# A table of routed rows, built by indirect DMA writes to DRAM instead of 0/1 products on TensorE

## The edit

The table now lies in DRAM (`slot_rows`, 128 x 38 rows of two floats: the row's index and its weight). SyncE first fills it with spare rows. VectorE works out for each of the 2 x 16 columns of tokens the place in the table, and GpSimd writes them with 32 indirect DMAs, 128 rows of 8 bytes each. SyncE waits for all of them, reads the table back four times by quarter (once for each block of 32 partitions) and once by lane, and loads the last expert once the piece rows are written. The products that filled the table (`fill_table`), those that picked the quarters (`pick_lanes`), the one-hot lanes that VectorE made for them and two copies on ScalarE are gone; `shared_down(2)` is no longer split, and `shared_down(3)` waits for nothing of the table.

```diff
+        slot_rows = nc.dram_tensor("slot_rows", (P * NSLOT, 2), F32, kind="Internal").ap()
...
-        slot_weight = router[:, 0:NSLOT]
+        slot_weight = router[:, 2 * NSLOT:3 * NSLOT]
+        by_lane = router[:, 0:2 * NSLOT].rearrange("p (i w) -> p i w", w=2)
+        by_piece = router[:, P:P + 8 * NSLOT].rearrange("p (q i w) -> p q i w", q=4, w=2)
...
-        row_in = rt(NT, 2 * NSLOT)
-        in_lane = rt(2, 4, P)
-        lanes = in_lane.rearrange("p a b c -> p (a b c)")
+        rows_of = rt(TOP * NT * 2).rearrange("p (k t w) -> p k t w", k=TOP, w=2)
+        weight = rows_of[:, :, :, 1]
+        place = rt(TOP, NT)
+        place_row = rt(TOP * NT).bitcast(U32).rearrange("p (k t) -> p k t", k=TOP)
+        spares = rt(2 * NSLOT).rearrange("p (i w) -> p i w", w=2)
...
+                if e == 1:
+                    sp.wait_ge(S["spares_set"], 1)
+                    sp.dma_start(slot_rows.rearrange("(p i) w -> p i w", p=P), spares).then_inc(S["spares_out"], 16)
             sp.wait_ge(S["down_mm"], 1)
             expert_load(LENT)
-            sp.wait_ge(S["routed"], 1)
+            sp.wait_ge(S["placed"], 16 * TOP * NT)
+            for j in range(4):
+                sp.dma_start(by_piece[j * QUARTER:(j + 1) * QUARTER],
+                             slot_rows.rearrange("(q c i) w -> c q i w", q=4, c=QUARTER)).then_inc(S["table_in"], 16)
+            sp.dma_start(by_lane, slot_rows.rearrange("(p i) w -> p i w", p=P)).then_inc(S["table_in"], 16)
+            sp.wait_ge(S["pieces_ready"], 1)
             expert_load(NE - 1)
...
-                if tb == B - 1 and t0 == 0:
-                    pe.wait_ge(S["pieces_ready"], 1)
-                elif tb and t0 == 0:
+                if 0 < tb < B - 1 and t0 == 0:
                     pe.wait_ge(S["acc_done"], tb)
...
-            def fill_table(c):
-                for n in range(4 * c, 4 * c + 4):
-                    pe.wait_ge(S["lane_ready"], n + 1)
-                    for j in range(4):
-                        mm = pe.matmul(ps7[:, 0:2 * NSLOT], in_lane[:, n % 2, j, :], row_in[:, 4 * (n % 4) + j, :],
-                                       start=(n + j == 0), stop=(n == 7 and j == 3), skip_group_check=True)
-                    mm.then_inc(S["table_mm"], 1)
-            def pick_lanes():
-                pe.wait_ge(S["pick_ready"], 5)
-                pe.wait_ge(S["routed"], 1)
-                for q in range(4):
-                    mm = pe.matmul(ps[:, 6, q * NSLOT:(q + 1) * NSLOT], pick[:, q, :], back, start=True, stop=True)
-                mm.then_inc(S["picked"], 1)
...
             shared_down(0)
             shared_up(2)
-            fill_table(0)
             shared_down(1)
             shared_up(3)
-            fill_table(1)
-            shared_down(2, 0, TT // 2)
-            pick_lanes()
-            shared_down(2, TT // 2, TT)
+            shared_down(2)
             shared_down(3)
...
-            act.wait_ge(S["table_mm"], 8)
-            act.activation(table, ps7[:, 0:NSLOT], ACT.Copy)
-            act.activation(slot_weight[:, :], ps7[:, NSLOT:2 * NSLOT], ACT.Copy).then_inc(S["table_out"], 1)
...
+            pool.wait_ge(S["spares_out"], 16)
+            for k in range(TOP):
+                pool.wait_ge(S["place_ready"], k + 1)
+                for t in range(NT):
+                    pool.indirect_dma_start(out=slot_rows, out_offset=bass.IndirectOffsetOnAxis(place_row[:, k, t:t + 1], 0),
+                                            in_=rows_of[:, k, t, :], in_offset=None).then_inc(S["placed"], 16)
...
+            dve.wait_ge(S["route_load"], 16)
+            link(dve.memset(spares, 0.0))
+            dve.tensor_scalar(spares[:, :, 0], spares[:, :, 0], spare_row, -1.0, ALU.add, ALU.add).then_inc(S["spares_set"], 1)
...
-            def table_parts(k):
+            def places(k):
                 full = [P, NT, NSLOT + 1]
                 link(dve.tensor_tensor(from_tile, slot[:, k, :].unsqueeze(2).to_broadcast(full),
...
                 link(dve.tensor_reduce(slot_tile[:, k, :], from_tile[:, :, 1:NSLOT + 1], AX_X, ALU.add))
                 link(dve.scalar_tensor_tensor(out=lane[:, k, :], in0=slot_tile[:, k, :], scalar=-float(P), in1=slot[:, k, :],
                                               op0=ALU.mult, op1=ALU.add))
-                if k:
-                    dve.wait_ge(S["table_mm"], 4)
-                full = [P, NT, NSLOT]
-                link(dve.tensor_tensor(row_in[:, :, NSLOT:2 * NSLOT], from_tile[:, :, 0:NSLOT], from_tile[:, :, 1:NSLOT + 1],
-                                       ALU.subtract))
-                link(dve.tensor_tensor(row_in[:, :, 0:NSLOT], row_in[:, :, NSLOT:2 * NSLOT],
-                                       token_no.unsqueeze(2).to_broadcast(full), ALU.mult))
-                link(dve.tensor_tensor(row_in[:, :, NSLOT:2 * NSLOT], row_in[:, :, NSLOT:2 * NSLOT],
-                                       weight[:, k, :].unsqueeze(2).to_broadcast(full), ALU.mult))
-            def table_lanes(k, n0, n1):
-                full = [P, 4, P]
-                for n in range(n0, n1):
-                    g = 4 * k + n
-                    if g >= 2:
-                        dve.wait_ge(S["table_mm"], g - 1)
-                    dve.tensor_tensor(in_lane[:, g % 2], slot_of.unsqueeze(1).to_broadcast(full),
-                                      lane[:, k, 4 * n:4 * n + 4].unsqueeze(2).to_broadcast(full), ALU.is_equal
-                                      ).then_inc(S["lane_ready"], 1)
+                link(dve.scalar_tensor_tensor(out=place[:, k, :], in0=lane[:, k, :], scalar=float(NSLOT), in1=slot_tile[:, k, :],
+                                              op0=ALU.mult, op1=ALU.add))
+                link(dve.tensor_scalar(rows_of[:, k, :, 0], token_no, -1.0, None, ALU.add))
+                dve.tensor_copy(place_row[:, k, :], place[:, k, :]).then_inc(S["place_ready"], 1)
             def finish_table():
-                dve.wait_ge(S["table_out"], 1)
-                link(dve.tensor_scalar(empty, table, 0.0, spare_row, ALU.is_equal, ALU.mult))
-                link(dve.scalar_tensor_tensor(out=result_at, in0=table, scalar=-1.0, in1=empty, op0=ALU.add, op1=ALU.add))
-                link(dve.tensor_copy(result_row[:, :], result_at))
-                link(dve.tensor_scalar(back, result_at, float(NTOK), -float(NTOK), ALU.is_ge, ALU.mult))
-                dve.tensor_tensor(back, result_at, back, ALU.add).then_inc(S["routed"], 1)
-            def piece_rows():
-                dve.wait_ge(S["picked"], 1)
-                dve.tensor_scalar(piece_row.rearrange("p q i -> p (q i)"), ps[:, 6, 0:4 * NSLOT], 4.0, piece_no, ALU.mult, ALU.add
-                                  ).then_inc(S["pieces_ready"], 1)
+                dve.wait_ge(S["table_in"], 16 * 5)
+                dve.wait_ge(S["pieces_set"], 4)
+                link(dve.tensor_scalar(back, by_piece[:, :, :, 0], float(NTOK), -float(NTOK), ALU.is_ge, ALU.mult))
+                link(dve.tensor_tensor(back, by_piece[:, :, :, 0], back, ALU.add))
+                link(dve.tensor_copy(result_row[:, :], by_lane[:, :, 0]))
+                link(dve.tensor_copy(slot_weight, by_lane[:, :, 1]))
+                dve.tensor_scalar(piece_row.rearrange("p q i -> p (q i)"), back.rearrange("p q i -> p (q i)"), 4.0, piece_no,
+                                  ALU.mult, ALU.add).then_inc(S["pieces_ready"], 1)
...
-            table_parts(0)
-            table_lanes(0, 0, 2)
+            places(0)
+            places(1)
             shared_out(0)
             shared_hidden(2)
-            table_lanes(0, 2, 4)
-            table_parts(1)
-            table_lanes(1, 0, 2)
             shared_out(1)
             shared_hidden(3)
-            table_lanes(1, 2, 4)
             finish_table()
-            piece_rows()
             shared_out(2)
```

More of the change, by code:

```diff
@@ L277, in program @@
         rd = sb("rd", [P, NT])
-        weight = sb("weight", [P, TOP, NT])
         tile_expert = sb("tile_expert", [P, NSLOT], U32)
         result_row = sb("result_row", [P, NSLOT], U32)
-        slot_weight = router[:, 0:NSLOT]
+        slot_weight = router[:, 2 * NSLOT:3 * NSLOT]
+        by_lane = router[:, 0:2 * NSLOT].rearrange("p (i w) -> p i w", w=2)
+        by_piece = router[:, P:P + 8 * NSLOT].rearrange("p (q i w) -> p q i w", q=4, w=2)
         rt_end = [(NE - 1) * WE]
@@ L311, in program @@
         from_tile = rt(NT, NSLOT + 1)
-        row_in = rt(NT, 2 * NSLOT)
-        in_lane = rt(2, 4, P)
-        lanes = in_lane.rearrange("p a b c -> p (a b c)")
+        rows_of = rt(TOP * NT * 2).rearrange("p (k t w) -> p k t w", k=TOP, w=2)
[3 more added lines that the diff above has]
+        spares = rt(2 * NSLOT).rearrange("p (i w) -> p i w", w=2)
+        lanes = rt(2 * 4 * P)
         passed = lanes[:, 0:E8 * NT].rearrange("p (e t) -> p e t", e=E8)
@@ L319, in program @@
         running = lanes[:, 4 * P:4 * P + 2 * (LEAD + NT) * E8].rearrange("p (b t e) -> p b t e", b=2, t=LEAD + NT)
-        table = rt(NSLOT)
```

(16 more changed lines are left out.)

## The computation

```python
x = x + tanh(g_xattn) * attention(layernorm(x), ctx)      # 4 x 512 tokens, 256 wide, 16 heads
xn = layernorm(x)
shared_out = expert(xn, sg, su, sd)                       # silu(h @ g.T) * (h @ u.T) @ d.T, 704 wide
probs = softmax(xn @ wr.T + rb)                           # 7 routed experts
scores, idx = top_k(probs, 2)
scores = scores / scores.sum(-1)
out = shared_out + sum over the two experts e of a token: score_e * expert(xn, rg[e], ru[e], rd[e])
x = x + tanh(g_ffn) * out
```

## Baseline

| what | value |
|---|---|
| time, median of 3 runs | 1318.05 us (1317.96 to 1318.23) |
| the profiled execution: its own time / its span | 1316.75 us / 1315.0 us |
| busy over the span: TensorE / VectorE / ScalarE / GpSimd | 97% / 68% / 64% / 38% |
| chain that ended last: share of TensorE | 93% |
| token slots known (end of line 1781) | 913.9 us |
| last expert's load issued / first copy of weights behind all loads | 973.38 / 984.90 us |
| piece rows written (line 1825) / first gather issued / first tile turned (line 1832) | 977.91 + 0.38 / 979.21 / 988.29 us |
| first matmul of the tile loop | 993.33 us |
| gather (line 1457), mean on GpSimd | 0.960 us |
| accumulating scatter (line 1467), mean on GpSimd | 1.612 us |
| end of the busy stretch of the DMA engines (expert loads) | about 940 us |

### Profiler output for the unedited kernel

The page is one execution under the profiler, slowest core; times in us unless marked ns, Lnnn a source line. Parts: engine busy times, 40 slices in busy tenths (PEclk is TensorE's granted clock), DMA queues, the critical chain, the costliest instruction groups (busy, mean ns, idle before and its releaser), DMA issues.

```text
span 1315.0 us, 23726 instructions
## 1 busy us (share of the span) xinstructions
PE 1270.6 (97%) x7876; PEld 695.6 (53%) x7877; DVE 896.8 (68%) x1787; ACT 848.1 (64%) x1243; POOL 498.6 (38%) x747
## 2 busy tenths in 40 slices
PE   8999999999999999999999999989999999999997
PEld 5654333333333333333333333445668988888886
DVE  6788899999999999999999998356422222222221
ACT  4655788888888888888888888641114444444442
POOL 5666121242232332412423324110015666666662
PEclk9999999999999999999999999999999999999999
DMA  8774222433423324324334234249632222222221
GB/s 251 234 238 161 76 80 81 124 99 93 133 85 110 116 83 125 103 76 139 95 90 129 83 108 150 65 129 232 137 104 55 31 32 32 32 32 32 32 32 23
DMA packets 94905, 133.58 MB, mean 102 GB/s; under 512 B 23212, under 2 KB 58156, under 8 KB 94683
## 3 DMA queue, kind: packets, MB, share of 16 engines
q1 hardware_dynamic: 83162, 122.16, 32.3%
q0 software_dynamic: 10336, 9.97, 5.2%
q10 hardware_dynamic: 1312, 0.27, 0.1%
HBM read 84.36 MB, written 47.55 MB: 100 GB/s over the span
## 4 chain that ended last, share of the span: by engine, by line
PE 93%; issue 3%; DVE 2%; DMA 1%; ACT 1%; SPq 0%; POOLq 0%; POOL 0%; DVEq 0%; ACTq 0%
PE ps L833 18%; PE ps L992 15%; PE ps L813 13%; PE ps L709 13%; PE ps L1021 8%; PE ps L943 6%; PE ps L787 3%; PE ps L958 3%; PE ps L816 3%; PE ps L721 2%; PE ps L717 2%; PE ps L713 1%; PE ps L801 1%; PE ps L790 1%; PE ps L919 1%
## 5 line engine op out<-in xcount | busy, mean ns | idle before, releaser
L1521 DVE TENSOR_REDUCE mx<-ps 128x1 f32<-128x512 f32 (+3 forms) x960 | 594.1, 652 | 45.8 <-PE ps L709 18.8
L1183 ACT ACTIVATE arena<-ps 128x1024 f32<-128x1024 f32 (+1 forms) x512 | 480.4, 989 | 67.0 <-PE ps L813 59.4
L833 PE MATMUL ps<-arena 128*32 128x512 f32 (+3 forms) x2048 | 272.3, 565 | 0.8 <-ACT rowst L1121 0.4
L1401 POOL TENSOR_SCALAR_AFFINE_SELECT arena<-arena 128x128 f32<-128x128 f32 x256 | 75.3, 294 | 490.4 <-ACT arena L1183 484.1
L992 PE MATMUL ps<-work,arena 128*128 128x128 f32 x1672 | 201.9, 277 | 17.5 <-issue 17.0
L992 PEld LDWEIGHTS ps<-work,arena 128*128 128x128 f32 x1672 | 197.5, 193 | 23.7 <-issue 21.4
L813 PE MATMUL ps<-arena 98*128 98x512 bf16 x624 | 198.0, 380 | 1.4 <-DMA arena<-rowst 1.3
L709 PE MATMUL ps<-arena 96*128 96x512 bf16 x576 | 197.6, 382 | 1.1 <-DVE arena L1607 0.6
L1457 POOL DMA_INDIRECT wp<-xn_rows,bv x152 | 145.9, 960 | 135.3 <-DVE bv L1825 85.1
L1260 ACT ACTIVATE arena<-arena 128x1024 f32 x76 | 78.2, 1051 | 71.8 <-remote 49.4
L833 PEld LDWEIGHTS ps<-arena 128*32 128x32 f32 x2048 | 54.0, 108 | 103.1 <-issue 86.1
(11 more groups left out here) (195 smaller groups left out, 1478.4 us busy)
## 6 DMA issues: line engine op xcount, KB each, us to landing
o_parts<-work SPq DMA_DIRECT2D x63, 256.0 KB, 3.3
arena<-in_experts SPq DMA_DIRECT2D x56, 176.0 KB
arena<-k_parts SPq DMA_DIRECT2D x48, 198.1 KB, 3.1
arena<-k_parts SPq DMA_DIRECT2D x48, 132.1 KB, 2.8
arena<-in_experts SPq DMA_DIRECT2D x7, 768.0 KB
k_parts<-work SPq DMA_DIRECT2D x16, 300.0 KB, 3.8
q_parts<-work SPq DMA_DIRECT2D x12, 384.0 KB, 3.3
arena<-q_parts SPq DMA_DIRECT2D x48, 96.0 KB, 2.2
```

Source lines behind the costliest of these rows:

```text
L833: mm = pe.matmul(ps[32 * q:32 * q + VW, 6, first:T], vst[:, r % VR, TT + kt if cross else kt, :], pr[:, c0:c0 + T - first], start=(phase = ...
L1183: act.activation(pr[:, c0:c0 + n], ps[:, 2 * (g % 2):2 * (g % 2) + 2, :].rearrange("p b n -> p (b n)")[:, 0:n], ACT.Exp, scale=SCALE).then ...
L1401: pool.affine_select(out=exps, in_=exps, pattern=[[1, P]], compare_op=ALU.is_ge, fill=0.0, base=0, channel_multiplier=-1).then_inc(S["mask ...
L1521: return dve.tensor_reduce(m, out, AX_X, ALU.max)
```

## Expected

The prediction took TensorE to bound the kernel where the change acts. Removed table products (2.7 us twice) and quarter picks (0.82 us) give 6.1 us, with added work hidden: 1312.0 us, range 1310.5 to 1319.0.

## Timing with the edit

The kernel now needs 0.73% more time.

The changed kernel takes 1327.64 us (median of 10 runs, 1325.86 to 1330.16) where the kernel before takes 1318.0 us in the same comparison: a ratio of 1.0073, with a 95% interval of 1.0058 to 1.0089. The change costs 9.6 us. The profiled execution took 1327.31 us, with a span of 1325.6 us; before it was 1315.0 us, so the two traces differ by 10.6 us.

What follows compares the result with a forecast made beforehand.

Steps and rivals of the forecast that it cites:

- The removed products are on the path that sets the end: Shared expert on TensorE: dropping two table-product batches saves 2.7 us twice, quarter picks 0.82 us, 6.1 us in all.
- 32 writes at the gather's pace, done by 957.5 us: GpSimd from about 916.5 us: each write takes 0.97 us plus 0.30 us, like a 128-piece gather, 41 us for 32.
- The rival that was named: GpSimd writes at 1.61 us plus 0.30: rows ready near 988.6, tiles start at 1001, 1326 us; slower overall given 0.19.
- Piece rows ready near 968 us, with 8 us of slack: Table read-back: last expert's load and first gather end near 979 us, before TensorE finishes the shared expert at 987.4 us.
- What is added runs elsewhere, under the shared expert: Added table work on VectorE, GpSimd and DMA runs beside TensorE's shared expert; no cost to TensorE was put in.
- The loop over 38 tiles moves as a whole: Tile loop behind the shared expert: stays the same and starts earlier, so the full 6.1 us reaches the end.

## Review

### Why the prediction was wrong

The main cause of the measured outcome is a cost that the prediction didn't have: the 32 indirect DMAs that GpSimd issues back to back (0.97 us each, 0.30 us between) slow the issue of TensorE's instructions to one per 0.70 us or a multiple of it, beginning 25.3 to 26.3 us after the first of them in the six traces that have it. From 942.05 to 961.03 us TensorE did nine matmuls, which take some 2.4 us at their usual pace (seven at 0.22 us, two at 0.43 us): 16.6 us lost, and 1.8 us more because the granted clock was at its lower level at the start of the matmuls behind (42 in 19.86 us, where 0.43 us each makes 18.0 us). With a single wait of 3.25 us after the 16th write, and nothing else altered, the slow issue was gone and the kernel took 1310.12 us against 1318.10 us before, while the same writes unbroken, with a second semaphore, took 1329.53 us on the same chip. On that chip one pause decides whether the change gains 8.0 us or loses 11.4.

Point by point:

- *The removed products are on the path that sets the end.* Right, but the term was mis-sized: 6.1 us forecast, 9.0 us measured. The prediction let TensorE wait for the last gated hidden piece of the block just computed (935.86 us) before it went on. But `shared_down(1)` reads the hidden rows of block 1, which had been finished a block earlier; only the table products stood between. What goes is the whole of both waits, 4.0 us each, and the 0.8 us of the quarter picks: 8.8 us. The 9.0 us are from the run with only half of the writes kept, which has no slow issue: there the stretch from `shared_down(0)` to the tile loop shrank from 88.22 to 79.21 us.
- *32 writes at the gather's pace, done by 957.5 us.* Right: the last was issued at 955.59 and ended at 956.56 us, 1.27 us each. The rival that was named, a pace of 1.61 us and more and a late table, didn't happen, though its price of +8 us was near the measured +9.6 us. The agreement is chance.
- *Piece rows ready near 968 us, with 8 us of slack.* The prediction's own terms add up to 967.0 us (957.5, 3, 5.5 and 1 us), which changes nothing. The table was read back at 957.7 to 959.9 us, but VectorE turned to it only when it reached that place in its program, at 982.2 us, because the shared expert was late. The table held nobody up in the kernel after. In the run with one pause, which held the writes up by 3 us, the piece rows were ready at 966.4 us. That is near the forecast because two terms without a row behind them, 3 us for the last write to land and 5.5 us for the reads, were too long: from the end of the last write to the piece rows it took 6.1 us, VectorE's 1.4 us included, where 9.5 us were put.
- *What is added runs elsewhere, under the shared expert.* This is the step that failed. The prediction priced the writes by GpSimd's time and by the DMA queues alone, and took an engine without a dependence on GpSimd to be untouched by it: the cost to TensorE was put at nothing, without a reason. It was 16.6 us of late instructions and 1.8 us of lower clock.
- *The loop over 38 tiles moves as a whole.* Nearly: it took 324.0 us after 321.5 us. It has waits of "issue" of its own, 16.9 us in 33 pieces between 1030 and 1300 us where the kernel before had 14.6 us in 23. In the run with one pause it also took 323.8 us, so about 2 us of the saving are given back there; that was in no term. Whether these are the change's or differ from chip to chip isn't settled.

The account closes: 9.0 us saved, 16.6 and 1.8 us lost, is +9.4 us, and the stretch grew from 88.22 to 97.66 us, by 9.4 us. It started 1.3 us earlier, so the loop began 8.1 us later (1001.61 after 993.49 us), and with 2.5 us in the loop that is the 10.6 us between the two traces.

What was ruled out, each by a run: the small writes to DRAM (with indirect reads in their place the ratio was 1.0071, the gaps the same); a place in TensorE's program (64 more instructions ahead left the onset at the same matmul but one); a moment such as the end of the expert loads (in a single run with the writes 24 us later the slow issue too began later, at 965.7 us); the completion semaphore passing 256 (with two semaphores the ratio was 1.0096); the space for descriptors (a single run with half of it, as far as the option does what its name says, had its onset at 20 landed DMAs, as the changed kernel has). With 0.5 us of other work and its waits between any two writes, 1.79 us each, there was no slow issue in 57 us.

What stays open is the path by which GpSimd's DMAs reach TensorE. One instruction per 0.70 us looks like a late delivery of instructions; that is argued, not shown, and it doesn't explain why TensorE's signal of a finished matmul came late as well: 6.6 us behind the matmul's start in the kernel after and 5.0 us in the run with the later writes, where 0.4 and 0.6 us are usual for these matmuls. The Trainium skill says in "Runtime: NRT & Kernel Launch", section "Instruction fetch mechanics", that each sequencer fetches its program over a DMA queue of its own in blocks of 16 KiB, 256 instructions. The trace agrees as to the blocks: one of its instruction queues has packets of 16384 bytes, which in TensorE's steady work come about every 250 of its instructions, at 915.0 and 971.4 us around the slow stretch. None is recorded within it, so a block that was merely late is not what the trace shows.

One rival is left that no run tests: the recording of the executions. The timed executions of the changed kernels were recorded, since each comes with a span and a granted clock. Each indirect DMA raises its semaphore 16 times, and the record doesn't keep up with that at the unbroken pace: from 942 to 957.5 us the kernel after has 197 DMA packets of 4 bytes, one for each step, and 31 recorded steps. With the writes 1.79 us apart the same window has 144 packets and 143 recorded steps, and no slow issue. Recorded steps are missing with the one pause too (73 of 255 between 940 and 961 us), so their loss alone doesn't slow TensorE. But a path that the engines share for their records, and that is full after some 25 us, would fit the onset, the cure by a pause or a slower pace, the late signals and the recovery behind the train. Whether the 16.6 us are lost in an execution that nobody records is not shown.

### What to carry to other kernels

Indirect DMAs from GpSimd can have a cost that no row of their own shows: in these recorded executions a long unbroken train of them slowed TensorE, which didn't depend on it. 16 in a row did no harm, and with 32 it began at the 20th or 21st. Where a kernel makes more than that beside a busy TensorE, try to break the train, by waiting for the first half to land or by putting other work of GpSimd between them, and look in the trace for waits of "issue" in straight-line code that come in steps of 0.7 us. If the kernel can also be timed without a recording, do so before paying for the pause.

And before a wait is priced, read which block the consumer waits for: a pipelined consumer may have had its input for a block's time, and then taking the obstacle away gives back all of the gap.

### What the hardware showed that was not expected

- Slow issue, in steps of 0.70 us per instruction, on TensorE, from 25.3 to 26.3 us after the first of a train of indirect DMAs at 1.27 us each, when 20 or 21 have been started and 19 or 20 have landed, until 3.1 to 4.1 us after the last has landed (961.0 against 957.3 us in the kernel after, 985.7 against 981.8 us with the writes later). TensorE's semaphore steps come late too, up to 6.6 us behind the start of a matmul where 0.4 us is usual. GpSimd itself keeps its pace throughout.
- It can come in bursts: with the writes later, TensorE ran 28 matmuls without a gap from 968.07 to 976.93 us between two slow stretches.
- An indirect write of 128 rows of 8 bytes costs GpSimd 0.97 us, as much as a gather of 128 rows of 256 bytes (0.96 us). With the DMA engines all but idle the first landed 2.0 us after its start (940.4 to 942.4 us). The Trainium skill gives a fixed cost of about 2.0 us for a DMA that GpSimd issues in "DMA: Bandwidth & Descriptors", section "Anatomy of one DMA — SWDGE (gpsimd) path", and here the trace agrees. Under the expert loads the first took about 8 us (915.96 to 923.9 us); there the measurement decides.
- The kernel before took 1318 us on two chips and 1329 us on two others. Between 1030 and 1300 us its trace from one of the former has 14.6 us of "issue" waits of TensorE, and the kernel with half the writes, on one of the latter, 20.8 us. None of these traces is of the kernel before on a chip where it took 1329 us, so the cause is open.
